# Node loop of a two-layer graph network, with another order of the stages, another place for the bias and another engine for two casts

## The edit

The bias is no longer added on GpSimd: it is split into three bf16 parts, written once as row 96 of each message chunk, and the one-hot of the messages gets a row of ones there, so the matmuls of `neighbours` contract over 97 rows. GpSimd is left with the loads alone, and x's buffer is free when `y` is made. The node loop's lists are ordered anew: VectorE centres the nodes two stages ahead, and the edges matmuls of a stage come after the first layer of the next. The split's two casts to bf16 run on ScalarE, the subtractions stay on VectorE. PSUM is one tensor, so that relu reads four banks, and the copy of the transposed nodes two banks, in one instruction each; the transposed nodes lie in the unused part of the relu's banks.

```diff
@@ -226,7 +226,8 @@
         win_ok = sb("win_ok", [SB, NB])
         end_n = sb("end_n", [SL, NWP])
 
-        ps = [ctx.enter_context(nc.psum_tensor(f"ps{n}", [P, 512], F32)) for n in range(8)]
+        ps_all = ctx.enter_context(nc.psum_tensor("ps", [P, 8 * 512], F32))
+        ps = [ps_all[:, 512 * n:512 * n + 512] for n in range(8)]
 
         paced = {e: sem(f"paced_{e}") for e in ("sp", "pool", "act", "dve", "pe")}
         owns = {e: Own(sem(f"own_{e}"), paced[e] if e in ("pool", "act") else None) for e in ("pool", "act", "dve", "pe")}
@@ -873,6 +874,7 @@
             return flat[:, at:at + k * c].rearrange("p (k c) -> p k c", k=k)
 
         XW, CW, AW, FW = GT * D, GT * RM, GT * RE, 2 * 3 * SL
+        KC = CH + 1
         x_in = [in_rows(b * XW, GT, D) for b in range(RING)]
         y = [in_rows((RING + b) * XW, GT, D) for b in range(RING)]
         chunk = [in_rows(2 * RING * XW + b * CW, GT, RM) for b in range(RING)]
@@ -900,19 +902,24 @@
         v_sb = part_of(arena, SL, GT, D)
         v_left = part_of(arena, SL, GT, D)
         v_part = parts_of(part_of(arena, SL, GT, KEY))
-        one_hot = [part_of(arena, SL, GT, P).rearrange("p k c -> p (k c)").bitcast(BF16)
+        one_hot = [part_of(arena, P, GT, P).rearrange("p k c -> p (k c)").bitcast(BF16)
                    .rearrange("p (n k c) -> p n k c", n=2, c=P) for _ in range(2)]
-        sel = [one_hot[b][:, 0, :, :] for b in range(2)]
+        sel = [one_hot[b][0:SL, 0, :, :] for b in range(2)]
         pick = [one_hot[b][:, 1, :, :] for b in range(2)]
         near = [part_of(arena, SL, GT) for _ in range(2)]
+        bias_left = part_of(arena, P, D)
+        bias_part = part_of(arena, P, KEY).bitcast(BF16).rearrange("p (n c) -> p n c", n=PARTS)
         assert taken[0] <= 2 * SB * RE
         s_all = zeros[0:SL, :].bitcast(BF16)
         s_in = [s_all[:, b * GT * SL:(b + 1) * GT * SL] for b in range(RING)]
         assert RING * GT * SL <= 2 * ZW
-        o_bank, hT_bank, pp_bank, z_bank, v_bank = (0, 1), 2, 3, (4, 5, 6, 7), 2
-
-        w = {n: sem(f"win_{n}") for n in ("x_short", "biased", "perm", "pp", "u", "z", "hid", "v_ps", "v", "sel", "pick",
-                                          "picked", "h", "hT_ps", "hT", "o_ps", "y")}
+        o_bank, pp_bank, z_bank, v_bank = (0, 1), 3, (4, 5, 6, 7), 2
+        z_all = ps_all[:, 4 * 512:8 * 512].rearrange("p (q c) -> p q c", c=512)
+        z_ps = z_all[:, :, 0:2 * SL]
+        hT_ps = z_all[:, 0:2, 2 * SL:2 * SL + 2 * P]
+
+        w = {n: sem(f"win_{n}") for n in ("x_short", "bias", "perm", "pp", "u", "z", "hid", "v_ps", "v0", "high",
+                                          "left", "mid", "v", "sel", "pick", "picked", "h", "hT_ps", "hT", "o_ps", "y")}
         x_loaded = [sem(f"win_x_loaded{b}") for b in range(RING)]
         ch_loaded = [sem(f"win_ch_loaded{b}") for b in range(RING)]
         a_loaded = [sem(f"win_a_loaded{b}") for b in range(RING)]
@@ -938,7 +945,7 @@
                     sp.reg_load(at, starts[0:1, 0, g * GT:g * GT + GT])
                     if g >= RING:
                         sp.wait_ge(ln["centred"], cn0 + g - RING + 1)
-                        sp.wait_ge(w["biased"], g - RING + 1)
+                        sp.wait_ge(w["y"], g - RING + 1)
                     if g == WG - 1:
                         full, short = last_nodes(x)
                         sp.dma_start(x_in[b][0:N % P, WR, :], short).then_inc(w["x_short"], 16)
@@ -967,17 +974,8 @@
                         pool.dma_start(f_in[b][DE * q:DE * q + DE, :, :],
                                        two.unsqueeze(0).to_broadcast([DE, 3, 2 * SL])).then_inc(a_loaded[b], 16)
 
-                for g in range(AHEAD):
+                for g in range(WG):
                     load(g)
-                for g in range(WG):
-                    b = g % RING
-                    if g + AHEAD < WG:
-                        load(g + AHEAD)
-                    pool.wait_ge(x_loaded[b], nth(g) * 16)
-                    if g >= RING:
-                        pool.wait_ge(stored[b], (nth(g) - 1) * 16)
-                    nc.gpsimd.tensor_tensor(y[b][:, :, :], x_in[b][:, :, :], biasb[:, :].unsqueeze(1).to_broadcast([P, GT, D]),
-                                            ALU.add).then_inc(w["biased"], 1)
 
             @block.vector
             def _(dve):
@@ -1017,7 +1015,7 @@
                         dve.wait_ge(w["picked"], g - 1)
                     own(nc.vector.tensor_tensor(near[c][:, :], chunk[b][0:CH, :, KEY], first_of[0:CH, g * GT:g * GT + GT],
                                                 ALU.subtract))
-                    nc.vector.tensor_tensor(pick[c][:, :, :], iota_n[0:CH, :].unsqueeze(1).to_broadcast([CH, GT, P]),
+                    nc.vector.tensor_tensor(pick[c][0:CH, :, :], iota_n[0:CH, :].unsqueeze(1).to_broadcast([CH, GT, P]),
                                             near[c][:, :].unsqueeze(2).to_broadcast([CH, GT, P]),
                                             ALU.is_equal).then_inc(w["pick"], 1)
 
@@ -1028,38 +1026,64 @@
                 def finish(g):
                     b = g % RING
                     dve.wait_ge(w["o_ps"], g + 1)
-                    dve.wait_ge(w["biased"], g + 1)
-                    nc.vector.tensor_tensor(y[b][:, :, :], y[b][:, :, :],
+                    if g >= RING:
+                        dve.wait_ge(stored[b], (nth(g) - 1) * 16)
+                    nc.vector.tensor_tensor(y[b][:, :, :], x_in[b][:, :, :],
                                             ps[o_bank[g % 2]][:, :].rearrange("p (k c) -> p k c", c=D),
                                             ALU.add).then_inc(w["y"], 1)
 
-                def values(g):
+                def value(g):
                     dve.wait_ge(w["v_ps"], g + 1)
                     if g >= 1:
-                        dve.wait_ge(w["o_ps"], g)
-                    own(nc.vector.tensor_tensor(v_sb[:, :, :], ps[v_bank][0:SL, :].rearrange("p (k c) -> p k c", c=D),
-                                                c0b[0:SL, :].unsqueeze(1).to_broadcast([SL, GT, D]), ALU.subtract))
-                    split(own, v_part, v_sb[:, :, :], v_left[:, :, :]).then_inc(w["v"], 1)
+                        dve.wait_ge(w["high"], g)
+                    nc.vector.tensor_tensor(v_sb[:, :, :], ps[v_bank][0:SL, :].rearrange("p (k c) -> p k c", c=D),
+                                            c0b[0:SL, :].unsqueeze(1).to_broadcast([SL, GT, D]),
+                                            ALU.subtract).then_inc(w["v0"], 1)
+
+                def value_left(g):
+                    dve.wait_ge(w["high"], g + 1)
+                    nc.vector.tensor_tensor(v_left[:, :, :], v_sb[:, :, :], v_part[:, :, 0, :],
+                                            ALU.subtract).then_inc(w["left"], 1)
+
+                def value_low(g):
+                    dve.wait_ge(w["mid"], g + 1)
+                    nc.vector.tensor_tensor(v_part[:, :, 2, :], v_left[:, :, :], v_part[:, :, 1, :],
+                                            ALU.subtract).then_inc(w["v"], 1)
+
+                def bias_row():
+                    own(nc.vector.tensor_copy(bias_part[:, 0, :], biasb[:, :]))
+                    own(nc.vector.tensor_tensor(bias_left[:, :], biasb[:, :], bias_part[:, 0, :], ALU.subtract))
+                    own(nc.vector.tensor_copy(bias_part[:, 1, :], bias_left[:, :]))
+                    own(nc.vector.tensor_tensor(bias_part[:, 2, :], bias_left[:, :], bias_part[:, 1, :], ALU.subtract))
+                    for c in range(2):
+                        own(nc.vector.memset(pick[c][CH:KC, :, :], 1.0))
+                    for b in range(RING):
+                        own(nc.vector.tensor_copy(chunk_p[b][CH:KC, :, :, :],
+                                                  bias_part[CH:KC, :, :].unsqueeze(1).to_broadcast([1, GT, PARTS, D])))
+                    dve.sem_inc(w["bias"], 1)
 
                 permute(0)
-                centre(0)
-                norm_sum(dve, 0, cn0 + 1)
+                for g in range(2):
+                    centre(g)
+                    norm_sum(dve, g, cn0 + g + 1)
                 norm_scale(dve, own, 0, cn0 + 1, None).then_inc(w["h"], 1)
+                bias_row()
                 for g in range(WG):
                     scans(g)
                     if g + 1 < WG:
                         permute(g + 1)
-                    select(g)
+                        norm_scale(dve, own, (g + 1) % 2, cn0 + g + 2, None).then_inc(w["h"], 1)
                     picks(g)
-                    if g + 1 < WG:
-                        centre(g + 1)
+                    if g + 2 < WG:
+                        centre(g + 2)
                     if g >= 1:
                         finish(g - 1)
-                    if g + 1 < WG:
-                        norm_sum(dve, (g + 1) % 2, cn0 + g + 2)
-                    values(g)
-                    if g + 1 < WG:
```

(70 more changed lines are left out.)

## The computation

```python
h = jnp.maximum(_layernorm(x, axis=-1), 0.0)
# layer 0
msg = h[src] * edge_weight[:, None]
agg = jax.ops.segment_sum(msg, dst, num_segments=100000)
x = x + agg @ W_neigh + b_neigh + h @ W_self.T
h = jnp.maximum(_layernorm(x, axis=-1), 0.0)
# layer 1: its result doesn't depend on h, only on the edges by their source
seg_sum, seg_max, seg_mean = ...   # of edge_attr, by src
h = jnp.concatenate([seg_sum, seg_max, seg_mean, u[batch]], axis=1)
h = jax.nn.relu(h @ W1 + b1)
x = x + h @ W2 + b2
```

## Where the time went without the edit

| what | value |
|---|---|
| median of 3 runs | 2837.47 us (2836.96 to 2839.41) |
| the profiled execution's own time | 2831.97 us |
| its span | 2830.2 us |
| VectorE (DVE) busy | 1827.7 us, 65% of the span |
| TensorE (PE) matmuls busy | 1385.3 us, 49% |
| GpSimd (POOL) busy | 1217.9 us, 43% |
| ScalarE (ACT) busy | 416.4 us, 15% |
| mean granted clock of TensorE | 0.609 of full speed |

### Its profile

How to read it: one execution, slowest core, us unless ns; L and a number is a source line. 1 busy time by engine, 2 the same in 40 slices (tenths; PEclk the granted TensorE clock), 3 DMA queues, 4 the chain that set the end, 5 groups by cost and what they waited for, 6 DMA issues and landing times. The chain is left out here.

```text
span 2830.2 us, 42264 instructions
## 1 busy us (share of the span) xinstructions
PE 1385.3 (49%) x14884; PEld 1142.5 (40%) x14885; DVE 1827.7 (65%) x3754; ACT 416.4 (15%) x986; POOL 1217.9 (43%) x1502
## 2 busy tenths in 40 slices
PE   1133323333221123222337777777777777777775
PEld 0122212222221112212226666666666665666665
DVE  1133434334446845544758888888888888888886
ACT  0011101011110001111111121211211212112211
POOL 7565655656561166665333333333333333333330
PEclk9956555555555555555556666666666666666665
DMA  9200000000014311111144444444444444444440
GB/s 241 45 10 9 11 10 9 11 9 11 10 52 112 77 50 55 56 51 47 56 96 105 100 100 106 101 99 102 100 103 105 98 102 102 102 106 98 101 100 21
DMA packets 405260, 203.66 MB, mean 72 GB/s; under 512 B 370375, under 2 KB 377799, under 8 KB 404407
## 3 DMA queue, kind: packets, MB, share of 16 engines
q1 hardware_dynamic: 254792, 93.02, 15.1%
q0 software_dynamic: 46976, 72.79, 10.8%
q10 hardware_dynamic: 103312, 35.54, 5.1%
HBM read 138.46 MB, written 62.73 MB: 71 GB/s over the span
## 5 line engine op out<-in xcount | busy, mean ns | idle before, releaser
L591 POOL DMA_INDIRECT xg_all<-in_x_dram,idx_src x391 | 379.8, 971 | 317.4 <-DVE xc L398 197.9
L597 POOL DMA_INDIRECT by_win<-rows,idx_win x391 | 385.6, 986 | 286.0 <-DVEq L313 165.6
L962 POOL DMA_DIRECT2D rows<-by_win x98 | 54.1, 552 | 918.8 <-DVE arena L1002 835.0
L426 PE MATMUL ps<-ident,h 128*128 128x128 f32 x588 | 151.6, 407 | 281.1 <-DVE h L411 199.7
L441 ACT ACTIVATE hT<-ps 128x512 f32<-128x512 f32 x147 | 87.8, 597 | 1013.1 <-PE ps L426 834.9
L1099 PE MATMUL ps<-w_sb,arena 128*96 128x64 f32 x1568 | 198.9, 295 | 76.1 <-ACT arena L1168 76.1
L1133 PE MATMUL ps<-wsT,hT 128*128 128x128 f32 x784 | 203.2, 441 | 67.3 <-ACT hT L441 67.3
L1099 PEld LDWEIGHTS ps<-w_sb,arena 128*96 128x96 f32 x1568 | 183.7, 206 | 105.0 <-ACT arena L1168 105.0
L1087 PE MATMUL ps<-arena,w1r 32*128 32x192 f32 x2352 | 225.3, 548 | 0.0
L1118 PE MATMUL ps<-arena 96*128 96x64 bf16 x2352 | 109.2, 213 | 226.6 <-DVE arena L435 226.6
L967 POOL DMA_DIRECT2D rows<-flag_d x392 | 214.1, 554 | 13.3 <-issue 13.2
(11 more groups left out here) (183 smaller groups left out, 2904.5 us busy)
## 6 DMA issues: line engine op xcount, KB each, us to landing
rows<-message SPq DMA_DIRECT2D x784, 36.4 KB, 1.7
rows<-flag_d POOLq DMA_DIRECT2D x392, 72.0 KB, 3.3
rows<-in_x_dram SPq DMA_DIRECT2D x97, 256.0 KB, 4.3
out_dram<-rows ACTq DMA_DIRECT2D x97, 256.0 KB, 2.6
message<-m_row SPq DMA_DIRECT2D x48, 388.0 KB
zeros<-slot_d POOLq DMA_DIRECT2D x98, 144.0 KB, 3.7
by_win<-zeros ACTq DMA_DIRECT2D x12, 808.5 KB
arena<-by_win SPq DMA_DIRECT2D x7, 1386.0 KB, 8.5
```

The source lines that it names most:

```text
L426: last = nc.tensor.transpose(ps[bank][:, P * k:P * k + P], h[b][:, 2 * k:2 * k + 2, :].rearrange("p a c -> p (a c)"), ident[:, :])
L591: nc.gpsimd.indirect_dma_start(out=xg[g % RX][:, t % GT, :], out_offset=None, in_=x, in_offset=bass.IndirectOffsetOnAxis(ap=idx_src[:, t:t ...
L597: nc.gpsimd.indirect_dma_start(out=by_win, out_offset=bass.IndirectOffsetOnAxis(ap=idx_win[0:parts, t:t + 1], axis=0), in_=rows[0:parts, t ...
```

## Measured

Run time went down by 7.7%.

The changed kernel took 2621.19 us (median of 9 runs, 2605.86 to 2624.67), the kernel before 2837.22 us (median of 10 runs). The ratio is 0.9229, with a 95% interval from 0.9206 to 0.9252.

The account below looks back on a forecast made before the run. The prediction took VectorE to bound the node loop. Its terms saved 2.0 us of a 13.6 us stage, 196 us over 98 stages, less some 10 us for bias row and longer start: 2650 us, range 2595 to 2745 us.

Parts of the forecast that it names:

- The sum: Node loop: 1.25 + 0.85 + 0.64 - 0.7 = 2.0 us saved a stage, 11.6 instead of 13.6 us.
- VectorE sets the pace in the node loop: Node loop before the change: VectorE, busy 11.9 us of a stage at either clock, was said to set the stage's length.
- The held multiply: Mean's multiply on VectorE, 1455 ns beside GpSimd's add against 205 ns in the message loop: 1.25 us a stage regained.
- 0.64 us of hidden wait: VectorE's wait for the square of the norm: centring two stages ahead hides it, 0.64 us a stage.
- The two casts of the split on ScalarE: Split in the node loop: casts moved off VectorE save 0.85 us a stage, against a new stall of some 0.7 us.
- The first cast: Split's handover from VectorE to ScalarE: the sum for the norm covers this cast, so VectorE does not wait there.
- Relu as one instruction: Relu on ScalarE in the node loop: a single instruction saves ScalarE time that is not on the path.
- The wait for the second layer: VectorE's wait for the second layer's output, 0.87 us a stage: stays about as long, now covered by select but delayed on TensorE.

## Review

### Why the prediction came out near the time, and where its reasons failed

The prediction said 2650 us with a range of 2595 to 2745 us; 2621.19 us was measured. The sum was nearly right, but the first sentence under it was wrong, and part of the nearness is luck.

**"VectorE sets the pace in the node loop": wrong for the kernel before.** There a circle through three engines set it: scaling of the nodes on VectorE, transposes on TensorE, their copy on ScalarE, product with `W_self` and first layer on TensorE, relu on ScalarE, second layer on TensorE, subtract and split on VectorE, then the scaling for the next stage. In the trace each step starts about where the last one ends, and one turn takes 13.07 us, the length of that stage. The number that was read the wrong way round was this: VectorE was busy 11.9 us in a stage of 13.06 us at a granted clock of 0.74 and in one of 13.94 us at 0.55. An engine that does the same work in both is not what makes one of them longer. TensorE is: in the longer stage the second layer took 2.82 us instead of 1.57 and the transposes 0.66 instead of 1.05, together 0.86 us more.

**The held multiply, 1.25 us a stage, "should come back in full": the size was right, the path wrong.** The multiply that makes the mean of a node's values out of their sum takes long while GpSimd adds the bias. With only the bias moved from GpSimd into the matmuls, in the old order, the multiply fell from 1.455 to 0.18 us, and the kernel took 1.0012 times what it took before (0.9991 to 1.0032). VectorE's wait for the squares of the norm, which ScalarE computes right behind relu, was 0.64 us a stage before and 1.92 us there: the time went from one line of VectorE's list to another. With GpSimd's add kept and only started after the nodes are centred, the multiply was 0.172 us, too, and the kernel took 0.9982 times what it took before. The cause of the hold stands: beside GpSimd's add of two SBUF tensors the multiply waited, while VectorE's sum into y, which reads one SBUF and one PSUM tensor, kept 0.680 us beside the same add. The Trainium skill, page "SBUF — State Buffer", section "Who interferes with whom", says that `tensor_scalar` can take a mode on the port pair that VectorE shares with GpSimd, where one blocks the other for the whole instruction, and that a VectorE instruction with at most one SBUF input outside those modes does not contend; both durations agree with it.

**The main cause of the measured outcome is the new order, which opens the circle, and then the bias's move, which only counts once the circle is open.** With the add back on GpSimd and the casts back on VectorE, and only the order and the single instructions of relu and copy left, the kernel took 0.9591 of the time before; a stage went from 13.68 to 12.59 us, 1.09 us. There VectorE was busy 284.36 of 300 us, against 261.13 before. From there the move of the bias is worth 1.07 us a stage (12.59 to 11.52), or 1.09 us with the casts on ScalarE (12.45 to 11.36), and nothing in the old order. The prediction had ascribed to the order only 0.64 us of hidden wait, and it had not seen that the order is the condition for the rest. Which part of the new order opens the circle stays open; relu as one instruction gave 0.14 us a stage in the old order.

**The two casts of the split on ScalarE, a net of 0.15 us a stage: the number was right, the reason only in part.** VectorE lost 0.85 us of work and waits 0.70 us (42.4 / 61) for the second cast, as predicted. The first cast, which the sum for the norm was to cover, costs another 0.10 us (6.4 / 61), so that VectorE's list gains 0.05 us. With the casts put back into the changed kernel a stage took 11.52 us against 11.36, but a stage without a wait for the second layer took only 0.06 us more (10.74 against 10.68). The rest came from long waits for the second layer, on 37 of 97 stages instead of 32, which the prediction did not have: luck.

**Relu as one instruction is "off the path": wrong in the old order.** It is a link of the circle, 1.35 us as four instructions and 0.90 us as one. Added to the kernel with the bias moved it shortened a stage by 0.14 us, and not by 0.45, as the granted clock fell from 0.66 to 0.62 and the second layer took 0.24 us more.

**The wait for the second layer "stays about as long": nearly.** It was 0.92 us a stage (90.4 / 98) and became 0.73 us (72.0 / 98). Before, each stage had it; after, 33 of 98 have it, mostly 2.2 us long. In the stage of 10.68 us the second layer took 1.49 us, and VectorE did not wait; in the one of 12.76 us it took 2.71 us, and VectorE waited 2.18 us. The same two lengths recur through the loop, 10.68 us in 65 stages and 12.75 us in 32. So a chain through TensorE still sets the length of a third of the stages: with the add put back on GpSimd the stages with that wait took 12.75 us, too.

**The sum.** Predicted 2.0 us a stage, measured 2.32. By VectorE's list: multiply 1.28, casts 0.85, wait for the square 0.64, wait for the second layer 0.19, less 0.80 for the two waits on ScalarE's casts (0.70 and 0.10), together 2.16; the last 0.16 was not taken apart. By causes, as the kernels with parts put back show them: order 1.09, bias 1.07, casts 0.16, where the prediction had 0.64, 1.25 and 0.15. The sum over VectorE's list came near because in 65 of 98 stages of the changed kernel VectorE waits for nothing but those casts: what leaves its list there leaves the stage. That the order was put 0.45 us too low and the bias 0.18 us too high, and that these partly cancel, is luck. The same sum would have been wrong by some 120 us for the bias's move alone.

### What to carry to other kernels

Before an instruction's time is counted as gain, look what the engine waits for next: if a wait on the same engine follows that another engine ends, the wait can grow by what was saved. An engine with the same busy time in stages of different length does not make the difference; follow the handovers from one step back to the same step of the next stage, and if they close without a gap, the circle is the stage. Here it paid to reorder first and to trim the busiest engine's list after it: the same edit gave 0.0 us a stage before the reordering and 1.1 us after it.

### What the runs showed of the hardware

The hold of the multiply began before the add's own record. In the changed kernel with the add put back on GpSimd, the multiply ran from 2108.30 to 2110.13 us, the add from 2108.81 to 2110.09 us. It waited for 0.51 us while the trace shows no GpSimd arithmetic, so the duration of the add alone, 1.28 us, is too small an estimate of the cost (POOL's spans are rough). GpSimd was issuing its loads up to 2108.79 us, but that alone does not hold the multiply: in the changed kernel, without the add, the multiply takes 0.17 us beside the same issues.

```profile
2006.06 2.18 POOL L974 DMA_DIRECT2D rows<-flag_d  x4
...
2007.77 0.17 DVE L398 TENSOR_SCALAR stat<-stat 128x8 f32<-128x8 f32 x1
```

A shorter step on another engine can cost clock. In the old order, with the bias moved and relu 0.45 us shorter, TensorE's wait for relu fell from 0.77 us a stage (50.5 / 66) to 0.28 us (19.0 / 67), and the granted clock of the loop from 0.66 to 0.62, a mean of the two levels of 1.2 and 2.4 GHz. The other executions point the same way: over the whole span, the first part of the kernel included, ten had 0.559 to 0.584 with the short relu, and ten had 0.587 to 0.628 without it. In the profiled execution of the changed kernel, with TensorE busy 229 instead of 217 of 300 us, the loop had 0.75; its other executions had 0.614 to 0.686 over the whole span against 0.707 in this one, and took no longer. Why the clock fell in one kernel and not in the other was not settled.
